# Mixture of experts on one core: expert rows weighted and added to the output in DRAM by accumulating scatters, in place of a last stretch of gathers

## What was changed

The table `token` has two columns, the token's number and its weight, and is filled with the number 8192 ahead of the scatters (8 bytes a row are scattered, not 4). `x3` is no separate tensor: the stage before writes it into the output in DRAM. In the stage of the experts VectorE adds the bias (one operation), then multiplies by the weight of each row (two operations). GpSimd adds the slot's 256 rows to the output with two indirect DMAs that accumulate. They are issued in GpSimd's own order of fetches, two slots late, and wait for the two of the slot before to land. Rows with the number 8192 lie out of bounds and are left out. The load of `x3`, the stores to `sorted_y`, the 128 gathers, the 128 VectorE operations behind them and the final stores are gone, and there are 71 slots.

```diff
-SLOTS = 2 * TOKENS // SLOT + E1
+SLOTS = 2 * TOKENS // SLOT + E1 - 1
...
-                        in_=ids[:, i:i + 1], in_offset=None).then_inc(scattered, 16)
+                        in_=rows_in[:, i, k, :], in_offset=None).then_inc(scattered, 16)
...
-            for b in range(B):
-                sp.dma_start(x3[:, b, :, :], x3_dram[b, :, :].rearrange("(i p) e -> p i e", p=P)).then_inc(x3_in, 16)
-            for t in range(SLOTS):
-                sp.wait_ge(y_out, t + 1)
-                sp.dma_start(y_dram[t * SLOT:(t + 1) * SLOT, :].rearrange("(a p) e -> p a e", p=P),
-                             y[:, t % RING_Y, :, :]).then_inc(y_stored[t % RING_Y], 16)
-            for b in range(B):
-                sp.wait_ge(added, NT * (b + 1))
-                sp.dma_start(out_dram[b, :, :].rearrange("(i p) e -> p i e", p=P), x3[:, b, :, :]).then_inc(stored, 16)
-            sp.wait_ge(stored, 16 * B)
...
             def fetch_weights(t):
                 r = t % RING_W
                 if t >= RING_W:
-                    pool.wait_ge(y_out, t - RING_W + 1)
+                    pool.wait_ge(summed, t - RING_W + 1)
...
+            def add_rows(t):
+                pool.wait_ge(y_out, 2 * (t + 1))
+                if t:
+                    pool.wait_ge(y_added, added(t - 1))
+                    pool.sem_inc(passed, 1)
+                for a in range(2):
+                    nc.gpsimd.indirect_dma_start(
+                        out=out_dram.rearrange("b t e -> (b t) e"),
+                        out_offset=bass.IndirectOffsetOnAxis(ap=out_row[:, a, t:t + 1], axis=0),
+                        in_=y[:, t % RING_Y, a, :], in_offset=None,
+                        bounds_check=TOKENS - 1, oob_is_err=False, compute_op=ALU.add).then_inc(y_added, 16)
...
             for t in range(SLOTS):
                 if t + 2 < SLOTS:
                     fetch_weights(t + 2)
                 if t + X_AHEAD < SLOTS:
                     fetch_rows(t + X_AHEAD)
-            pool.wait_ge(tables, 3)
-            for t in range(SLOTS - RING_Y, SLOTS):
-                pool.wait_ge(y_stored[t % RING_Y], stores(t))
-            for g in range(B * NT):
-                ...
-                for k in range(2):
-                    at = (b * 2 + k) * NT + i
-                    nc.gpsimd.indirect_dma_start(
-                        out=yg[:, r, k, :], out_offset=None, in_=y_dram,
-                        in_offset=bass.IndirectOffsetOnAxis(ap=y_row[:, at:at + 1], axis=0)).then_inc(yg_in[r], 16)
+                if t >= 2:
+                    add_rows(t - 2)
+            add_rows(SLOTS - 2)
+            add_rows(SLOTS - 1)
+            pool.wait_ge(y_added, added(SLOTS - 1))
...
             for t in range(SLOTS):
                 dve.wait_ge(y_done, t + 1)
                 dve.wait_ge(w_in[t % RING_W], 16 * (t // RING_W + 1))
+                if t >= 2:
+                    dve.wait_ge(y_out, 2 * (t - 1))
+                nc.vector.tensor_tensor(y_sum[:, t % 2, :, :], y_bank[t % 2][:, :, :],
+                                        b2_of(t).unsqueeze(1).to_broadcast([P, 2, E]), ALU.add).then_inc(summed, 1)
+                dve.wait_ge(summed, t + 1)
                 if t >= RING_Y:
-                    dve.wait_ge(y_stored[t % RING_Y], stores(t - RING_Y))
-                nc.vector.tensor_tensor(y[:, t % RING_Y, :, :], y_bank[t % 2][:, :, :],
-                                        b2_of(t).unsqueeze(1).to_broadcast([P, 2, E]), ALU.add).then_inc(y_out, 1)
-
-            dve.wait_ge(x3_in, 16 * B)
-            for g in range(B * NT):
-                ...
+                    dve.wait_ge(y_added, added(t - RING_Y))
+                for a in range(2):
+                    nc.vector.tensor_scalar(y[:, t % RING_Y, a, :], y_sum[:, t % 2, a, :], weight[:, a, t:t + 1],
+                                            None, ALU.mult).then_inc(y_out, 1)
```

More of the change, by code:

```diff
@@ L699, in close, with mixtures_and_scan @@
         assert self.n == self.per_seq, (self.sem, self.n)
-def mixtures_and_scan(nc, c, x_dram, gated_dram, x3_dram, xn_dram, token_dram, table_dram, b_dram, kept, spent):
+def mixtures_and_scan(nc, c, x_dram, gated_dram, x3_dram, xn_dram, token_dram, table_dram, b_dram, filled, spent):
     ctx = ExitStack()
@@ L736, in mixtures_and_scan @@
         ids = sb("ids", [P, NT])
+        rows_in = sb("rows_in", [P, NT, 2, 2])
         def norm_buffers(name, x, xn, xT):
@@ L810, in mixtures_and_scan @@
         blank = f1_flat[:, 0:E1 * ROOM // P]
+        to = sb("to", [P, 2, NT])
         r1 = route_buffers("r1", E1, 0)
@@ L944, in _ @@
             sp.wait_ge(blank_set, 1)
-            sp.dma_start(token_dram.rearrange("(p r) o -> p (r o)", p=P), blank).then_inc(blank_stored, 16)
+            for k in range(2):
+                sp.dma_start(token_dram[k * (E1 * ROOM // 2):(k + 1) * (E1 * ROOM // 2), :]
+                             .rearrange("(p r) o -> p (r o)", p=P), blank).then_inc(blank_stored, 16)
             sp.dma_start(table_dram[:, 0:W1 + W2], c["w12"].rearrange("e p n -> (e p) n")).then_inc(table_in, 16)
@@ L1049, in _ @@
             nc.gpsimd.memset(ones[:, :], 1.0).then_inc(ones_set, 1)
-            nc.gpsimd.memset(blank, 0.0).then_inc(blank_set, 1)
+            nc.gpsimd.memset(blank, float(TOKENS)).then_inc(blank_set, 1)
             nc.gpsimd.memset(m_xc[:, :, 0:TAPS - 1], 0.0).then_inc(pad_set, 1)
@@ L1099, in scatter @@
                 for k in range(2):
-                    pool.wait_ge(place_done, 2 * (seq + 1))
+                    pool.wait_ge(place_done, 3 * (seq + 1))
                     pool.sem_inc(passed, 1)
@@ L1140, in turn @@
                         pool.sem_inc(passed, 1)
-                        nc.gpsimd.tensor_scalar(ids[:, :], ids[:, :], float(L), None, ALU.add).then_inc(counted, 1)
+                        nc.gpsimd.tensor_scalar(rows_in[:, :, :, 0:1], rows_in[:, :, :, 0:1], float(L), None, ALU.add).then_inc(counted, 1)
                         pool.wait_ge(counted, t - 2)
@@ L1201, in keep @@
                 dve.sem_inc(passed, 1)
-                s.mark(nc.vector.tensor_copy(kept.weight[:, bass.ds(seq, 1), :, :].rearrange("p o i k -> p (o i) k"),
-                                             r1.weight[:, :, :]))
+                nc.vector.tensor_copy(rows_in[:, :, :, 1:2], r1.weight[:, :, :].unsqueeze(3)).then_inc(place_done, 1)
             def settle(seq, s):
@@ L1207, in settle @@
                 psum = pt.psum("ranks")[:, 0:2 * NT * E1].rearrange("p (w i e) -> p w i e", w=2, e=E1)
-                s.mark(nc.vector.tensor_copy(place[:, 0, :], kept.filled[:, :]))
+                s.mark(nc.vector.tensor_copy(place[:, 0, :], filled[:, :]))
                 for i in range(NT):
                     s.wait()
-                    dst = place[:, i + 1, :] if i + 1 < NT else kept.filled[:, :]
+                    dst = place[:, i + 1, :] if i + 1 < NT else filled[:, :]
                     s.mark(nc.vector.tensor_tensor(dst, psum[:, 1, i, :], place[:, i, :], ALU.add))
@@ L1221, in settle @@
                 dve.sem_inc(passed, 1)
-                to = kept.place[:, bass.ds(seq, 1), :, :].rearrange("p o k i -> p (o k) i")
                 for k, at in enumerate((at_one, at_two)):
@@ L1386, in _ @@
             nc.vector.tensor_tensor(before[:, :], inclusive, ident[:, :], ALU.subtract).then_inc(pick_set, 1)
-            nc.vector.tensor_scalar(kept.filled[:, :], iota[:, 0:E1], float(ROOM), None, ALU.mult)\
+            nc.vector.tensor_scalar(filled[:, :], iota[:, 0:E1], float(ROOM), None, ALU.mult)\
                 .then_inc(filled_set, 1)
+            for k in range(2):
+                nc.vector.tensor_copy(rows_in[:, :, k, 0:1], ids[:, :].unsqueeze(2)).then_inc(filled_set, 1)
             nc.vector.tensor_copy(picks, picks_f).then_inc(pick_set, 1)
@@ L1393, in _ @@
             dve.wait_ge(pick_set, 2)
-            dve.wait_ge(blank_stored, 16)
-            dve.wait_ge(filled_set, 1)
+            dve.wait_ge(blank_stored, 32)
+            dve.wait_ge(filled_set, 3)
             def turn(t, r, a, b, s, d):
@@ L1936, with experts @@
 RING_Y = 4
-RING_G3 = 8
 LEVELS = TOKENS // SLOT
[L1941 to L1950, removed]
+def experts(nc, c, xn_dram, token_dram, table_dram, filled, out_dram):
     ctx = ExitStack()
@@ L1973, in experts @@
         jump = sb("e_jump", [P, E1 - 1])
-        back = sb("e_back", [P, E1 - 1])
         slot = sb("e_slot", [P, SLOTS])
@@ L1980, in experts @@
         w_row = sb("e_w_row", [P, SLOTS], U32)
+        x_row_f = sb("e_x_row_f", [P, 2, P])
         x_row = sb("e_x_row", [P, 2, P], U32)
+        out_row = sb("e_out_row", [P, 2, P], U32)
+        weight = sb("e_weight", [P, 2, P])
+        spare = sb("e_spare", [P, 1])
+        gap = sb("e_gap", [P, 1])
         slot_p = sb("e_slot_p", [P, 1])
@@ L1986, in experts @@
         block_row = sb("e_block_row", [P, 1], U32)
-        tokens = sb("e_tokens", [P, SLOT])
+        tokens = sb("e_tokens", [P, SLOT, 2])
```

(77 more changed lines are left out.)

## The program it belongs to

```python
xt = x.reshape(-1, d)                                # x: layer norm of the residual stream
gate_logits = xt @ Wg.T + bg
w, idx = jax.lax.top_k(gate_logits, K)               # K = 2
w = jax.nn.softmax(w, axis=1)
h = jax.nn.relu(jnp.einsum('td,ehd->eth', xt, W1) + b1[:, None, :])
y = jnp.einsum('eth,eoh->eto', h, W2) + b2[:, None, :]
comb = (jax.nn.one_hot(idx, E, dtype=xt.dtype) * w[..., None]).sum(axis=1)
out = jnp.einsum('eto,te->to', y, comb)              # then added to the residual x
```

## Baseline

| what | value |
|---|---|
| median of 3 runs | 5111.15 us (5110.52 to 5114.61) |
| the profiled execution's own time | 5108.34 us |
| its span in the trace | 5106.5 us |
| mean granted TensorE clock | 0.868 |
| busy: PE, VectorE, ScalarE, GpSimd | 79%, 68%, 50%, 46% |
| from 4600 to 4800 us (steady slots): PE, VectorE, ScalarE, GpSimd busy | 200.00, 19.36, 61.47, 77.04 us |
| the same stretch: PE clock, DMA share, GB/s | 1.00, 0.68, 232 |
| from 5000 to 5110 us (gathers): PE, VectorE, GpSimd busy | 0.00, 36.49, 76.23 us |

### Its profile

The page is one execution under the profiler, slowest core; times in us unless marked ns, Lnnn a source line. Parts: engine busy times, 40 slices in busy tenths (PEclk is TensorE's granted clock), DMA queues, the critical chain, the costliest instruction groups (busy, mean ns, idle before and its releaser), DMA issues. The chain is left out here.

```text
span 5106.5 us, 67305 instructions
## 1 busy us (share of the span) xinstructions
PE 4055.2 (79%) x21846; PEld 2794.0 (55%) x21846; DVE 3480.9 (68%) x4538; ACT 2546.6 (50%) x3418; POOL 2333.7 (46%) x1334
## 2 busy tenths in 40 slices
PE   3999999688888888888888888888887654599960
PEld 2766666345555555555555555555554433488850
DVE  4444444234999998998998998999999987100013
ACT  1777677324655654654654655655655332133310
POOL 1000000003557557567566566566576575433337
PEclk7999999898888898898988988988988666799985
DMA  2455557821211211121121122122111110666645
GB/s 89 105 159 168 162 169 202 254 57 48 66 48 56 61 59 49 51 72 51 52 68 55 50 64 59 50 63 60 52 60 39 32 35 24 230 231 234 234 154 153
DMA packets 342712, 500.98 MB, mean 98 GB/s; under 512 B 32202, under 2 KB 218827, under 8 KB 331867
## 3 DMA queue, kind: packets, MB, share of 16 engines
q1 hardware_dynamic: 314794, 375.60, 24.6%
q0 software_dynamic: 27568, 120.96, 7.1%
HBM read 390.86 MB, written 115.04 MB: 99 GB/s over the span
## 5 line engine op out<-in xcount | busy, mean ns | idle before, releaser
L1094 POOL TENSOR_TENSOR m_dBx<-dtx,m_B 128x1024 f32<-128x1024 f32 x512 | 1219.2, 2385 | 1081.5 <-DVE m_h L1358 1075.1
L1358 DVE TENSOR_TENSOR_SCAN m_h<-m_dA,m_dBx 128x1024 f32<-128x1024 f32 x512 | 1475.3, 2882 | 80.9 <-POOL m_dBx L1094 80.3
L1567 ACT ACTIVATE m_dA<-m_dt,A 128x511 f32<-128x511 f32 x1024 | 682.4, 713 | 1269.9 <-DVE m_h L1358 1268.5
L1804 PE MATMUL bank<-ident,m_h 128*128 128x128 f32 x4096 | 680.2, 312 | 519.9 <-DVE m_acc L1370 478.0
L1804 PEld LDWEIGHTS bank<-ident,m_h 128*128 128x128 f32 x4096 | 534.4, 160 | 765.9 <-DVE m_acc L1370 309.5
L1370 DVE SCALAR_TENSOR_TENSOR m_acc<-bank,m_CT,m_acc 128x512 f32<-128x512 f32 x960 | 663.8, 731 | 76.3 <-PE bank L1804 75.9
L1698 PE MATMUL bank<-f_xT,gu_w 128*128 128x512 f32 x1280 | 652.5, 659 | 3.3 <-issue 2.5
L1698 PEld LDWEIGHTS bank<-f_xT,gu_w 128*128 128x128 f32 x1280 | 263.1, 217 | 288.5 <-issue 288.5
L595 PE MATMUL t_bank<-t_T,t_V 128*16 128x128 f32 (+3 forms) x6144 | 398.0, 279 | 0.0
L2191 DVE TENSOR_TENSOR e_y<-e_bank,e_w 128x512 f32<-128x512 f32 x72 | 49.8, 691 | 492.6 <-PE e_bank L2256 492.6
L1047 POOL MEMSET half<- 128x4 f32 x1 | 0.1, 101 | 837.6 <-issue 837.6
(11 more groups left out here) (221 smaller groups left out, 6230.1 us busy)
## 6 DMA issues: line engine op xcount, KB each, us to landing
m_B<-b_rows SPq DMA_DIRECT2D x256, 256.0 KB, 3.3
t_T<-pad_coefficients SPq DMA_DIRECT2D x192, 304.0 KB, 3.6
gu_w<-in_gu_w SPq DMA_DIRECT2D x160, 256.0 KB, 3.8
convolved<-t_result SPq DMA_DIRECT2D x96, 256.0 KB, 2.4
t_conv<-convolved SPq DMA_DIRECT2D x96, 256.0 KB, 3.9
gated<-t_gated SPq DMA_DIRECT2D x96, 256.0 KB, 3.7
f_h<-gated SPq DMA_DIRECT2D x16, 1536.0 KB, 8.3
sorted_y<-e_y SPq DMA_DIRECT2D x72, 256.0 KB, 2.1
```

The costliest lines, as they stand in the source:

```text
L1094: nc.gpsimd.tensor_tensor(m_dBx[:, part, :], dtx[:, part, :], m_B[:, n % 2, :].unsqueeze(1).to_broadcast([P, HALF, L]), ALU.mult)\
L1358: nc.vector.tensor_tensor_scan(h, a, b, 0.0, ALU.mult, ALU.add).then_inc(scanned, 1)
L1567: last = nc.scalar.activation(m_dA[:, j, 1:], m_dt[r][:, j, 1:], ACT.Exp, scale=A[:, j, n:n + 1])
L1804: last = nc.tensor.transpose(ph.psum("h", n, i)[:, j * P:(j + 1) * P], m_h[n % 2][:, j, i * P:(i + 1) * P], ident[:, :])
```

## On the chip

Faster: a run takes 3.2% less time than it did.

| | before | after |
|---|---|---|
| median | 5111.67 us (5110.52 to 5114.61, 4 runs) | 4949.56 us (4946.48 to 4951.37, 4 runs) |
| ratio | | 0.9681, 95% interval 0.9665 to 0.9698 |
| span of the profiled execution | 5106.5 us | 4948.7 us |
| steady slots, 4600 to 4800 us: PE, GpSimd busy | 200.00, 77.04 us | 193.63, 159.73 us |
| the same stretch: DMA share, GB/s | 0.68, 232 | 0.84, 221 |

The kernel became 3.2% faster, 162 us. Three lines of the page after: the span, what is left of the chain of waits, and the costliest group that is new. The chain now breaks off a few steps from the end, so it says nothing of the slots.

A forecast was written before the change was run, and what follows sets the result against it. TensorE was taken to set the pace in steady slots, with GpSimd barely fitting. 5111.2 - 171.4 - 7.35 + 8 = 4940 us, plus 8 us for stretched slots, gave 4948 us, range 4925 to 5050 us.

The forecast's parts named there:

- In the steady slots TensorE sets the pace, 7.35 us a slot: Experts' stage, steady slots: the chain of waits steps from slot to slot in 7.35 us, all matmuls.
- The tail of 171.4 us goes and one slot of 7.35 us: After the last bias addition only gathers and adding run; removing them saves 171.4 us, one slot fewer saves 7.35 us.
- A new tail of 8 us: Behind the last slot: two multiplications, two issues and one landing (2.8 us if plain), put at 8 us for slower accumulates.
- Five issues of 1.25 us are 6.3 us of 7.35: GpSimd in each slot: five indirect DMAs barely fit beside TensorE's pace; 8 us allowed for some slots stretched.
- the case that the adds cost a microsecond more per slot: Slots: an accumulating issue or landing costs a microsecond more per slot, 71 us in all, giving 5011 us.
- The load of x3 at the head goes and small operations come, about even: Head of the experts' stage: losing the x3 load and gaining a few small operations was put at about even.
- The strongest way to the other side: Slots: accumulating pair lands 8 us behind its last issue, slot becomes 10.5 us, adding 224 us, 5164 us; slower overall 0.09.

## Afterwards

### Why the prediction held, and which of its terms were off

The main cause of the outcome: the kernel became faster (5111.67 to 4949.56 us, ratio 0.9681) because its last stretch, 128 gathers and the adding behind them, ran after all other work, and the adds that replace it run beside the matmuls of later slots. From the last slot's bias operation to the end of the program it was 172.1 us in the trace before and is 17.4 us after. What the adds cost was measured by leaving them out: 4919.34 us, 25 us less by the ratios (0.9681 and 0.9632). Against the 172 us that went, that is the price of the new way.

That the time came out within 2 us of the 4948 us forecast is luck in part: two terms were sized too low, by 8.7 and 8.6 us, and one that was put at nothing gave 12.4 us back.

Point by point:

**In the steady slots TensorE sets the pace, 7.35 us a slot.** True of the kernel before: from the second bias operation on all steps are of 7.34 or 7.35 us, but for the last two (6.90 and 3.46). After the change it holds for the first 18 slots alone. Then GpSimd sets the pace.

**The tail of 171.4 us goes and one slot of 7.35 us.** Both were right: the tail is removed, and the slot counts at 7.35 us since no other stretch moved with it.

**A new tail of 8 us: two multiplications, two issues, one landing of 2.8 us or a bit more.** This term was sized too low by 8.7 us (the part from the last bias operation is 17.38 us long and the sum had 0.69 + 8). The landing was right. What the sum left out is a second pair of adds with its wait, and the end of the program behind the last landing. The chain of waits breaks off here, so the end is read from GpSimd's timeline:

```profile
4932.76 1.55 POOL L2073 DMA_INDIRECT out<-e_y,e_out_row  x1 [1.99 <-DVE e_y L2173]
4934.61 1.55 POOL L2073 DMA_INDIRECT out<-e_y,e_out_row  x1 [0.30 <-issue]
4938.17 1.55 POOL L2073 DMA_INDIRECT out<-e_y,e_out_row  x1 [2.01 <-issue]
4940.02 1.55 POOL L2073 DMA_INDIRECT out<-e_y,e_out_row  x1 [0.30 <-issue]
```

and from the instructions of the stage's end, in GpSimd's sequencer (count, ns, start us):

```profile
L1947 POOLq DRAIN  x1: 5527/5527/5527, 4942.9 to 4942.9; - x1
```

Two pairs stand behind the last slot's multiplications (they end at 4932.67 us), not one: GpSimd is late, and each pair waits for the landing of the pair before it. That wait is most of the 2.01 us before the third row: its data had been ready for over 5 us. The last add landed 2.7 us after its issue began, at 4942.72 us, no slower than the 2.8 us of a plain gather, and the program ended 5.98 us later. All but 0.45 us of that is the instruction above, with which GpSimd closes the stage (DRAIN, 5.53 us). From the last bias operation on the 17.38 us are 1.44 to the first row, 3.40 + 2.01 for the pair that the sum did not have, 3.40 for the last pair's issue, 1.15 until it has landed, and 5.98 to the end.

With half of the row gathers moved to SyncE GpSimd was not late, and this part took 13.3 us: the last pair was issued 2.7 us sooner behind the last bias operation, and the closing instruction took 4.14 us. Without the adds it took 2.35 us. In the kernel before it was hidden: it ended at 5103.09 us and the last store landed at 5106.14.

The Trainium skill, page "DMA: Bandwidth & Descriptors", section "Rules for kernel authors", says that nothing holds the bytes of an accumulate's destination between its read and its write, so that another write in between is lost, and that one has to wait for the earlier DMA's semaphore. Two experts' slots can hold the same token, so by that rule the wait between pairs must stay. No run here shows a lost addition, and the wait was not taken away.

**Five issues of 1.25 us are 6.3 us of 7.35; that fits, but barely, and 8 us go to part of the slots being stretched by a few tenths.** The mechanism named, GpSimd's room, was the right one. The price of an issue was not: the rows were of plain gathers, and an accumulate costs GpSimd 1.60 us and not 0.95. That is 0.6 us twice a slot, and the loop is 7.66 us instead of some 6.4. The stretch is 16.6 us. The prediction had the case that the adds cost a microsecond more per slot and priced it at 71 us in all. The microsecond came (two adds at 0.6 us more), and in the slots it cost a quarter of that, since most of it went into time in which GpSimd had been waiting. Where TensorE is held up, it is by the weights: in all 28 steps above 7.37 us the next first layer started about 0.1 us after its weights landed. Four runs carry this:
- with plain scatters to the same rows the issue took 1.01 us, no slot was stretched, and the kernel took 4928.33 us;
- with plain scatters and GpSimd filled up to a loop of 7.76 us it took 4945.73 us, at a DMA share of 0.60;
- with the accumulates, but half of the row gathers moved to SyncE as plain loads of the same bytes, it took 4927.98 us, at a DMA share of 0.85, and no slot was stretched;
- with the accumulates and without the bounds check the issue took 1.6 us and the kernel 4948.54 us, so the check costs nothing that these times can tell.

By the ratios, the kernels in which GpSimd has room (0.9649 and 0.9650) and those in which it has none (0.9681, 0.9686 and 0.9687) lie 16 to 19 us apart, with half an interval of 0.0013 to 0.0017, or 7 to 9 us, on each. The spacing of the slots in the traces is sharper: 495.18 us for 68 steps where GpSimd has room (three of these kernels gave 495.18 or 495.19), 511.2 to 514.1 where it has none.

The Trainium skill's page "DMA: Bandwidth & Descriptors", section "SWDGE vs HWDGE vs iDMA", says that an accumulate during a DMA must be issued by GpSimd, where a program on that engine builds the descriptors. By that rule the adds can't be moved to SyncE, but plain transfers can. The trace agrees in part: the time of an issue on GpSimd depends on what the DMA is to do (1.60 us against 1.01 us). In the section "Anatomy of one DMA — SWDGE (gpsimd) path" the same page of the Trainium skill calls the generation of descriptors small and variable. What GpSimd spends on issuing is not small here, it is 6.13 us of a loop of 7.66, and the measurement decides.

**Why the 0.31 us by which GpSimd's loop of 7.66 us is too long did not cost 68 x 0.31 = 21 us.** GpSimd starts ahead. It issued the weights of slot 7, counted from 0, at 4431.38 us, and the bias operation behind which that slot's first layer can start was at 4441.56 us: 10.2 us ahead, of which 6.4 us are needed to land (the median). The other 3.8 us last for 12 slots at 0.31 us, and the first long step is the 19th. From there every slot pays.

**The load of x3 at the head goes and small operations come, about even.** It was 12.35 us in the kernel's favour, and this is what made good the two terms that were too low: 4948 + 8.7 + 8.6 - 12.4 gives 4953 us, against 4949.56 measured (the terms come from the two profiled spans, which differ by 157.8 us, and the medians differ by 162.1). The traces place the 12.35 us: 2.6 us lie ahead of the last routing operation (at 4355.50 us before, 4352.86 after; no cause was found for them). 5.0 us come up to the start of the experts' stage, mostly at the wait for the last scatters into the table of tokens, where GpSimd idled 8.29 us before and 2.58 us after. 4.7 us come between the start of the experts' stage and its third slot. There the token table's gather lands after 3.3 us instead of 6.9, with the 8.4 MB of x3 no longer beside it, and part is given back by the new operations on the rows. No run took the head apart, so these are readings and not tested causes. Nor is the figure sharp: in the traces of the six experiments, of which no edit aims at the head, the third slot's bias operation started between 4415.53 and 4420.27 us (4419.52 in the changed kernel, 4431.87 before).

**The strongest way to the other side** was an accumulating pair that lands in 8 us behind its issue, 5164 us in all. It landed in 4.1 us (median from the start of its issue, 4600 to 4800 us), and in that stretch GpSimd never stood idle for more than 0.7 us ahead of an add, where 0.30 us is the gap between any two issues.

### What to carry to other kernels

A stretch that runs alone at the end is worth its whole length when its work can go beside a stage that another engine limits. What it costs there is to be asked of the engine that has to issue it: add up its issues and the gaps between them per step, and compare the sum with the step, since a busy share of 80% can mean no time left. The price of an issue must be that of the same kind of DMA. And a lead over the limiting engine hides a deficit for some steps: look at the end of a loop and not at its beginning to see who sets the pace. A new tail is to be counted to the last instruction of the program: what closes a stage is part of it when nothing else hides it.

### What the runs showed of the hardware that was not expected

- An indirect DMA of 128 rows of 1 KB costs GpSimd about 1 us if it is plain (row gathers 0.95 to 1.00 us, scatters 0.98 to 1.04), and 1.55 to 1.69 us if it accumulates, with or without a bounds check, and with rows in order or not.
- The accumulate also raised the DMA share from 0.64 to 0.83 and the landing from 2.5 to 4.1 us (medians of stretches of the steady slots), and TensorE lost nothing by either as long as GpSimd had room.
- The instruction with which GpSimd closes the stage (DRAIN) took 5.53 us in the changed kernel, 4.14 us with one gather less per slot, 4.72 us with plain scatters and 2.35 us without the adds. Why was not tried.
- Scatters of single table rows landed sooner with 8 bytes a row than with 4: 4.1 against 5.8 us (medians of 128), with the issue at 0.97 and 0.96 us. This was not tried apart from the rest of the change.
